# Row normalisation of a Flamingo block with mixture of experts: applied by ScalarE instead of VectorE in six of eight places

**Profile.** The page is one execution under the profiler, slowest core; times in us unless marked ns, Lnnn a source line. Parts: engine busy times, 40 slices in busy tenths (PEclk is TensorE's granted clock), DMA queues, the critical chain, the costliest instruction groups (busy, mean ns, idle before and its releaser), DMA issues.

```text
span 879.3 us, 17127 instructions
## 1 busy us (share of the span) xinstructions
PE 785.8 (89%) x4685; PEld 701.8 (80%) x4694; DVE 454.9 (52%) x909; ACT 301.6 (34%) x586; POOL 521.8 (59%) x377
## 2 busy tenths in 40 slices
PE   4778779987797979999999999999899999999992
PEld 3655667766585869999999999998799999999991
DVE  5898788889866633333333333333333433333333
ACT  1537247367433222333233323332223332322220
POOL 1323567485756782250787653594981388878882
PEclk9898999999889999999999999999899999999997
DMA  8355483497123425252456445363563259779999
GB/s 302 113 200 192 154 317 142 164 372 289 62 84 147 173 83 177 85 171 74 147 185 195 129 136 183 97 204 114 167 216 130 73 182 221 179 157 221 216 211 322
DMA packets 68347, 153.56 MB, mean 175 GB/s; under 512 B 6720, under 2 KB 8768, under 8 KB 68320
## 3 DMA queue, kind: packets, MB, share of 16 engines
q0 software_dynamic: 23888, 70.86, 29.6%
q1 hardware_dynamic: 32768, 59.03, 19.9%
q10 hardware_dynamic: 11664, 23.33, 7.2%
HBM read 85.43 MB, written 67.76 MB: 174 GB/s over the span
## 4 chain that ended last, share of the span: by engine, by line
PE 48%; POOL 20%; DVE 16%; issue 6%; ACT 4%; DMA 2%; ACTq 1%; POOLq 1%; SPq 0%; DVEq 0%
PE bank L724 25%; PE bank L741 13%; POOL acc L685 9%; POOL ring_lo L503 4%; PE bank L1183 3%; PE bank L732 2%; PE bank L854 2%; DVE amax L1669 2%; POOL dispatched L562 2%; POOL ring_lo L519 2%; POOL ring_hi L501 2%; ACTq L1342 1%; PE bank L749 1%; DMA landing<-expert_out,out_row 1%; DMA wa<-in_fside_BxS2xS_dram 1%
## 5 line engine op out<-in xcount | busy, mean ns | idle before, releaser
L724 PE MATMUL bank<-ring_hi,xr_hi 128*128 x632 | 161.8, 337 | 9.0 <-DVE xr_lo L2115 9.0
L724 PE MATMUL bank<-ring_lo,xr_hi 128*128 x632 | 154.4, 326 | 0.0
L724 PE MATMUL bank<-ring_hi,xr_lo 128*128 x632 | 154.2, 325 | 0.0
L501 POOL CAST ring_hi<-raw 128x1408 fp32r<-128x1408 f32 x34 | 46.8, 1376 | 168.5 <-PE bank L724 150.3
L1239 ACT ACTIVATE ht_hi<-bank 128x384 fp32r<-128x384 f32 x95 | 46.6, 491 | 231.7 <-PE bank L732 227.8
L724 PEld LDWEIGHTS bank<-ring_hi,xr_hi 128*128 128x128 f32 x632 | 109.7, 190 | 16.8 <-issue 10.4
L2124 DVE TENSOR_TENSOR ht_lo<-bank,ht_hi 128x384 fp32r<-128x384 f32 x79 | 44.1, 558 | 151.5 <-ACT ht_hi L1239 151.4
L741 PE MATMUL bank<-ring_hi,ht_hi 112*128 (+3 forms) x285 | 114.8, 403 | 4.0 <-ACT spare L1334 2.7
L741 PE MATMUL bank<-ring_lo,ht_hi 112*128 (+3 forms) x285 | 112.5, 395 | 0.0
L724 PEld LDWEIGHTS bank<-ring_hi,xr_lo 128*128 128x128 f32 x632 | 112.1, 189 | 0.0
L724 PEld LDWEIGHTS bank<-ring_lo,xr_hi 128*128 128x128 f32 x632 | 112.0, 189 | 0.0
(11 more groups left out here) (233 smaller groups left out, 1331.5 us busy)
## 6 DMA issues: line engine op xcount, KB each, us to landing
raw<-in_L_ffn_w_routed_dram POOLq DMA_DIRECT2D x32, 704.0 KB, 5.5
x_in<-dispatched SPq DMA_DIRECT2D x79, 264.0 KB, 2.8
expert_out<-zero_rows ACTq DMA_DIRECT2D x9, 2304.0 KB, 14.7
expert_out<-y_out SPq DMA_DIRECT2D x79, 256.0 KB, 2.0
raw<-in_L_ffn_w_routed_dram POOLq DMA_DIRECT2D x16, 448.0 KB
dispatched<-zero_rows SPq DMA_DIRECT2D x1, 4224.0 KB, 29.3
acc<-in_x_dram SPq DMA_DIRECT2D x4, 1024.0 KB, 11.3
raw<-in_L_ffn_w_routed_dram POOLq DMA_DIRECT2D x16, 256.0 KB
```

Source lines behind the costliest of these rows:

```text
L501: g.tensor_copy(hi, raw13[:, :, m, :]).then_inc(s[rounded], 1)
L724: last = mm(outs[m], half[:, c * P:(c + 1) * P], ring13(w, slot_at, c, m), start=(c == 0 and half is x_hi and w is ring13_hi), stop=(c == ...
```

**Starting point.**

- time, median of 3: 881.02 us (880.12 to 881.11)
- profiled execution, span: 879.3 us
- TensorE busy: 785.8 us (89%)
- VectorE busy: 454.9 us (52%)
- ScalarE busy: 301.6 us (34%)
- GpSimd busy: 521.8 us (59%)

**Reference program.**

```python
def _layernorm(x, axis=-1, eps=1e-05):
    m = jnp.mean(x, axis=axis, keepdims=True)
    v = jnp.var(x, axis=axis, keepdims=True)
    return (x - m) / jnp.sqrt(v + eps)

def _smooth_quant_linear(x, w):
    amax_x = jnp.max(jnp.abs(x), axis=0)
    amax_w = jnp.max(jnp.abs(w), axis=0)
    s = jnp.sqrt(jnp.maximum(amax_x, EPS) / jnp.maximum(amax_w, EPS))
    s = jnp.maximum(s, EPS)
    xs = x / s
    ws = w * s
    x_scale = jnp.maximum(jnp.max(jnp.abs(xs), axis=-1, keepdims=True), EPS) / QMAX
    w_scale = jnp.maximum(jnp.max(jnp.abs(ws), axis=-1, keepdims=True), EPS) / QMAX
    x_q = jnp.clip(jnp.round(xs / x_scale), -QMAX, QMAX)
    w_q = jnp.clip(jnp.round(ws / w_scale), -QMAX, QMAX)
    return x_q @ w_q.T * x_scale * w_scale.T

def _expert_forward(xe, guw, dw):
    h = _smooth_quant_linear(xe, guw)
    gate, up = jnp.split(h, 2, axis=-1)
    return _smooth_quant_linear(jax.nn.silu(gate) * up, dw)

# ffn(x): sigmoid scores choose 4 of 16 experts per token
#   shared_out = silu(x @ w1_shared) * (x @ w3_shared) @ w2_shared
#   each expert: silu((x @ w1) * (x @ w3)) @ w2, summed with the router's weights

x = x + tanh(g_xattn[0]) * vmap(_expert_forward)(_layernorm(x), fside, ctx)
x = x + tanh(g_ffn[0]) * ffn(_layernorm(x))
```

**Modification.** Six applications move: for normalisation 1 those of batches 0, 2 and 3, for normalisation 2 those of batches 0, 1 and 2. In these VectorE computes only two columns of four values per partition, rstd = 1/std and shift = -mean * rstd (`ln_scale`), and ScalarE computes x * rstd + shift for each of the four row tiles (`ln_rows`). The applications of normalisation 1 of batch 1 and of normalisation 2 of batch 3 stay as they were. For batch 0, `ln_scale` stands ahead of the four column maxima of the weights, where `ln_apply` stood behind them; for the second normalisation of batch 0, it stands one `first_out` earlier.

```diff
+                "shift": sb(f"shift{L}", [P, ROWS], F32),
...
+            "shift": sb("shift1b", [P, ROWS], F32),
...
@@ ScalarE
+            def ln_rows(b, n, turn):
+
+                act.wait_ge(s["ln_scaled"], turn)
+                m = small_of(b, n)
+                if n == 1 and uses(b, 1):
+                    act.wait_ge(s["xq_t1"], ROWS * uses(b, 1))
+                if n == 2 and b == 2:
+                    act.wait_ge(s["scattered"], 16 * SCATTERS)
+                for r in range(ROWS):
+                    dst = xa_of(b, 1)[:, r, :] if n == 1 else xn2_row(b, r)[:, 0:D]
+                    nc.scalar.activation(dst, acc_tile(b * ROWS + r), ACT.Identity,
+                                         bias=m["shift"][:, r:r + 1],
+                                         scale=m["rstd"][:, r:r + 1]).then_inc(
+                                             s[("xn_ready", "xn2_ready")[n - 1]], 1)
...
             ln_root(0, 1)
+            ln_rows(0, 1, 1)
             smooth_root(0, 1)
...
             copy_s(0, 2)
+            ln_rows(2, 1, 2)
             for part in range(0, 3):
                 clear_results(part)
             copy_s(1, 1)
...
             ln_root(3, 1)
             ln_root(0, 2)
+            ln_rows(0, 2, 3)
             for r in range(4):
                 silu_gate(1, r)
...
             ln_root(1, 2)
+            ln_rows(1, 2, 4)
             a1(3)
             for n in range(2, 4):
                 quantised_copy(2, 1, n)
...
             scores(1)
+            ln_rows(3, 1, 5)
             for r in range(1, 3):
                 silu_gate(2, r)
...
             ln_root(2, 2)
+            ln_rows(2, 2, 6)
             for n in range(5, 8):
                 quantised_copy(3, 1, n)
...
@@ VectorE
+            def ln_scale(b, n):
+
+                m = small_of(b, n)
+                dve.wait_ge(s[f"ln_std{n}"], b + 1)
+                link(v.reciprocal(m["rstd"][:, :], m["std"][:, :]))
+                v.scalar_tensor_tensor(m["shift"][:, :], m["mean_var"][:, :, 0], -1.0,
+                                       m["rstd"][:, :], ALU.mult, ALU.mult).then_inc(
+                                           s["ln_scaled"], 1)
+
...
             ln_stats(0, 1)
+            ln_scale(0, 1)
             for c in range(4):
                 w_max(0, 1, c)
-            ln_apply(0, 1)
             for c in range(2):
                 x_max(0, 1, c)
...
             first_out(0, 0)
-            ln_apply(2, 1)
+            ln_scale(2, 1)
             for r in range(1, 3):
                 first_out(0, r)
...
             ln_stats(0, 2)
-            for r in range(2):
+            first_out(1, 0)
+            ln_scale(0, 2)
+            for r in range(1, 3):
                 first_out(1, r)
-            ln_apply(0, 2)
-            first_out(1, 2)
             gated(1, 0)
...
             ln_stats(1, 2)
-            ln_apply(1, 2)
+            ln_scale(1, 2)
             sh_product(3)
...
             sh_low(1)
-            ln_apply(3, 1)
+            ln_scale(3, 1)
             for r in range(4):
                 normed_low(1, r)
...
             sh_product(7)
-            ln_apply(2, 2)
+            ln_scale(2, 2)
             for c in range(2):
                 w_max(3, 2, c)
```

**Forecast.** No engine was taken as full in the first 320 us; chains of waits between engines set the stage's end. Terms -1.9 - 6.8 + 1.5 + 2.8 + 2.5 gave -1.9 us, hence 879.1 us, range 875.5 to 884.0.

**Outcome.** Run time went up by 0.93%.

| | before | after |
|---|---|---|
| time, median | 881.07 us (880.12 to 882.27, 4 runs) | 889.05 us (887.46 to 889.79, 4 runs) |
| profiled execution, span | 879.3 us | 886.7 us |
| first load of a tile in the expert stage | 312.05 us | 320.56 us |

The ratio is 1.0093 (95% interval 1.0072 to 1.0114): the kernel became 8 us slower. The forecast was 879.1 us, slightly faster, with 884.0 us as its upper bound. The loss lies in the first stage: the profiled execution reaches the expert stage 8.5 us later.

The account below looks back on a forecast made before the run.

Parts of the forecast that it names:

- The exchange of busy time: First stage: six blocks, 11.5 us, leave VectorE, which gains six shifts of 0.3 us each; ScalarE gets 24 operations, 17 us.
- The other blocks partly fall into ScalarE's idle time; I count 2.5 us for them.: Delay on ScalarE's in-order queue from moved blocks other than batch 2's ahead of the clears: 2.5 us added.
- The other four on the chain give back 6.8 us of VectorE.: Four other VectorE row normalisations on the chain of waits: 6.8 us saved, less about 1.5 us for the shifts.
- For the first batch the 1.93 us fall out whole.: Batch 0, before its transposes: ScalarE is idle, rows are ready while VectorE reduces weight columns, saving the whole 1.93 us.
- For batch 2 all 2.8 us count: At 57 to 62 us, the block delays three clears and the scale-row copy on the chain: 2.8 us added.
- The strongest way to the other side: Three second normalisations: rows 1.2 us later, SiLUs and PSUM copies pushed back 2.8 us; stage about 3 us later, 884 us.
- The latency of the rows, its first half: Three second normalisations, whose rows are themselves awaited: each becomes 1.2 us longer in latency on ScalarE.

**Why the prediction was wrong.**

The prediction said 879.1 us, 1.9 us less than before, with a range up to 884.0 us; measured were 889.05 us. The main cause: for the second normalisation of batches 1 and 2, ScalarE has its hands full, and a block of 2.93 us in its fixed order pushes back work that others wait for. With these two blocks put back on VectorE, the other four still moved, the kernel took 879.2 us against 879.7 us of the kernel before; with them alone moved it took 890.6 us; and with four activations for nobody (3.34 us in all at batch 2's place, 3.35 us at batch 1's) at the same two places, all rows staying on VectorE, it took 888.3 us. The run with the activations for nobody makes it a matter of ScalarE's queue and not of where the rows are made.

Step by step:

- *The exchange of busy time* (11.5 us off VectorE less six shifts of 0.3 us, 17 us onto ScalarE) came out about as said: VectorE's busy time fell by 11.7 us where the two terms leave 9.7 us, ScalarE's rose by 17.1 us. The shift took 0.17 us, and 1.7 us of VectorE's fall is one scaling of 128x4 values that took 0.30 us instead of 1.96 us, for another reason (last section). The ScalarE row was put at 0.71 us and took 0.80 us; a block took 2.93 us where 2.8 us were reckoned.
- *"The other blocks partly fall into ScalarE's idle time; I count 2.5 us for them."* This is the step that failed. The 2.5 us stood for four blocks, and two of these, moved alone, cost 10.9 us. Idle time was taken as a share of the whole stage, where it is a matter of each place. In the kernel before, ScalarE is busy 5.40 us of the 6 us from 144 to 150 us and 6.45 us of the 7 us from 205 to 212 us. The two blocks made the way from the square root to the first copy of the transposed rows longer by 3.0 us (batch 1) and by 4.3 us (batch 2), and the time rose by 8 us where the sum had a gain. The block of batch 0's second normalisation cost 3.4 us at its place (from 0.7 us ahead to 2.7 us behind), made good later, 1.7 us of it by the scaling just named, which is luck and nothing that the prediction reckoned with; that of batch 3's first normalisation cost nothing (4.1 us behind on both sides of it).
- *The block is not the whole price.* At 210 us TensorE waited 3.96 us for a copy where it had waited 0.59 us; after that wait its granted clock was 0.58 on average for 4 us, and four transposes took 1.08 us instead of 0.63 us, the eleven matmuls and transposes up to 217 us losing 1.3 us in all (the sum of their rows is 3.30 us where it was 2.04 us). The Trainium skill's page "TensorE: Matmul & The Clock Gate" (Part 1: The HAM clock gate) says that the clock depends on how busy TensorE has lately been and that the states are 1.2 and 2.4 GHz. The trace agrees: 1.00 ahead of the wait, 0.58 behind it, 1.00 from 217 us. At the place of batch 1, too, the clock was lower behind TensorE's wait of 2.44 us: 0.72 on average from 150 to 156 us, 1.00 before the change.
- *"The other four on the chain give back 6.8 us of VectorE."* This failed too. A piece of the chain of waits that goes away uncovers what stood beside it. With the two costly blocks back on VectorE, the other four were worth nothing that could be measured (ratio 1.000, 0.9986 to 1.0014). In that kernel VectorE's freed time at 84 us turned into a wait for ScalarE's SiLU:

```profile
83.35 0.75 DVE L1761 SCALAR_TENSOR_TENSOR hidb<-bank,q_scale1b,wscale1b 128x512 f32<-128x512 f32 x1 [0.19 <-PE bank L874]
87.23 0.42 DVE L1770 TENSOR_TENSOR xa<-hidb 128x256 f32<-128x256 f32 x1 [3.12 <-ACT hidb L1318]
```

- *"For the first batch the 1.93 us fall out whole."* In the kernel after, the rows were ready at 15.91 us and transposed from 17.07 us instead of 17.67 us, but the next instruction on TensorE waited for the load of the second linear's weights, which ended the chain's DMA piece at 18.84 us. The statistics of that run also began 1 us later (9.32 against 8.34 us, when x had landed). The ratio of scales was ready at 21.99 us, as before (21.97 us). With the two costly blocks put back it came 0.44 us earlier: that is what this step was worth there.
- *"For batch 2 all 2.8 us count"* (its rows ahead of the clears): the copy of the scale row behind the rows came 0.77 us earlier than before, and the copy of the other scale row ahead of the block 0.94 us earlier, so the block cost 0.2 us where 2.8 us were counted. The DMA issues did not begin behind the rows but beside them, at 55.14 us, and ended at 61.30 us; ScalarE stood idle for 3.18 us until then where it had been idle 5.83 us. The rows lay almost whole in that idle time.
- *The strongest way to the other side* was named rightly in kind (copies and SiLUs pushed back by 2.8 us that TensorE waits for) and mis-sized: it put about 3 us on three such blocks, 884 us, where two blocks moved alone cost 10.9 us (9.4 to 14.9 us). The latency of the rows, its first half, is the small part: with two VectorE operations ahead of the rows at both places and nothing moved, the kernel took 882.7 us, 3.0 us more (1.1 to 4.0 us), and its trace was 1.0 us and 0.9 us longer at the two places, where the changed kernel was 4.0 us and 4.4 us longer.

Not settled: moving the two blocks behind the waited-for copies brought 890.6 down to 886.8 us; what of the rest is ScalarE's time and what is later rows stays open, and a finer cut (single rows between the copies) wasn't tried. With only batch 2's block moved the time was 6.5 us longer (5.1 to 8.1 us); batch 1's block wasn't tried alone. That the two blocks alone lost 10.9 us and all six 8.0 us can be scatter, as the intervals overlap.

**What to carry to other kernels.**

When work moves to an engine that looks half idle, read that engine's timeline at each place where the work would stand: the time is free only where the engine waits anyway (as during the 5.83 us of idle time beside DMA issues here), and what stands behind the block and is awaited can pay for it in full (a wait of 0.59 us became 3.96 us for a block of 2.93 us), plus the clock that TensorE loses in its wait. Pieces of one engine on the chain of waits are an upper bound of what taking them away gives; look for what ends next beside each. An experiment with work for nobody at the same place of the queue tells the cost of the place from that of the data.

**What the runs showed of the hardware.**

VectorE's small operations can be far longer than their size. In the kernel before, a product on 128x2 values at 97.48 us took 3.04 us (3.03 to 3.06 us in all eight kernels measured here) and ended with GpSimd's subtraction; the like form on 128x4 values took 0.16 us at 102.24 us:

```profile
97.30 3.19 POOL L503 TENSOR_TENSOR ring_lo<-raw,ring_hi 128x1408 fp32r<-128x1408 f32 x1
97.48 3.04 DVE L1686 TENSOR_TENSOR ratio<-amax 128x2 f32<-128x2 f32 x1
...
102.24 0.16 DVE L1686 TENSOR_TENSOR ratio<-amax 128x4 f32<-128x4 f32 x1
```

The Trainium skill's page "SBUF — State Buffer" (SBUF: two separate sides) says that VectorE and GpSimd share a port pair under an exclusive lock, which a VectorE operation with two SBUF inputs needs too when the GpSimd operation reads SBUF, and that the loser waits for the whole instruction. The trace agrees: 97.30 + 3.19 = 100.49 us, and 97.48 + 3.04 = 100.52 us.

This can swallow lost time as well as won time. The scaling ahead of that product (first the kernel before, then the kernel after) began 2.7 us later and ended 1.0 us later, each time just behind a cast on GpSimd (95.84 + 1.38 = 97.22 us, and 96.88 + 1.37 = 98.25 us):

```profile
95.29 1.96 DVE L1684 TENSOR_SCALAR amax<-amax 128x4 f32<-128x4 f32 x1
95.84 1.38 POOL L501 CAST ring_hi<-raw 128x1408 fp32r<-128x1408 f32 x1
...
96.88 1.37 POOL L503 CAST ring_hi<-raw 128x1408 fp32r<-128x1408 f32 x1
97.98 0.30 DVE L1716 TENSOR_SCALAR amax<-amax 128x4 f32<-128x4 f32 x1
```
